# The output maximum writes its four columns side by side, and the scatter reads them in order

## The chip, the cores and the metric

One Trainium2 chip; the same program runs on 8 cores, each on 2 of the 16 images. The metric is the device time of the slowest core in microseconds (us), launch to end. In the profile PE is TensorE's matmuls, PEld its weight loads, DVE is VectorE, ACT ScalarE, POOL GpSimd, SP the queue of SyncE that only issues DMAs.

## What is computed

Two layers on x of shape (16, 64, 128, 128), all float32. Layer 0 takes a Hartley transform of each image, mixes the channels of the 20 x 20 lowest modes with a weight, transforms back, smooths over all four axes and sets the columns of the middle to zero. Layer 1 is a residual block on the result:

```python
out = _bn(x, bn0_g, bn0_b, bn0_m, bn0_v)
out = _conv3x3(out, w1)
out = _bn(out, bn1_g, bn1_b, bn1_m, bn1_v)
out = _prelu(out, prelu1_a)
out = _conv3x3(out, w2)
out = _bn(out, bn2_g, bn2_b, bn2_m, bn2_v)
out = out + x
out = _prelu(out, prelu2_a)
```

The last line is what the change touches: `where(x >= 0, x, a * x)` for each channel.

## The kernel before, in words

**Two halves.** Up to about 165 us a core streams its images' neighbourhood and the mixing weights from memory, splits each value into a rounded part and a remainder for TensorE's rounded float32 type, and reduces everything to modes. From then on it works in on-chip memory alone: the inverse transform, the two convolutions and the output.

**Groups.** Only 35 pairs of output columns have to be computed: the smoothed input is zero in the middle, and the output there repeats one column. Each image (b = 0, 1) is worked in nine groups (g = 0 to 8) of four column pairs. A tensor of a group has 128 partitions, which are 2 x 64: the column's parity in its pair (par) and the channel; along the partition lie the four pairs e and the 128 rows h. n = 9b + g numbers the groups from 0 to 17. Group 4 straddles the image's edge: its four pairs fall into one and two real ones, so its scatter has two parts.

**A group's steps in the second half**, in the order of their dependence:
- TensorE multiplies the group by the lifting table (`lift_rows`, L1106), ScalarE takes the negative part (`neg_lift`, L562), VectorE forms the first PReLU into `act_f` (`prelu1`, L808), GpSimd three of four differences for a fast convolution (`transform`, L363 and L365) and VectorE the fourth (`pair_sums`, L816), ScalarE and VectorE split it into `v_hi` (L581) and `v_lo` (L823).
- TensorE multiplies (`conv2`, L1120); ScalarE copies one half of the products out (`m12`, L592), GpSimd makes their sum and difference (`pq`, L373 and L374), and VectorE adds the other half out of TensorE's memory: `sum2`, L841, into `y2[:, n % 2]`, 512 elements for a partition, the pairs e one after the other, each with its 128 rows.
- VectorE's `final_sum` (L843 to L851) is the second PReLU: `max(y2 * A2, y2)`, into `y3[:, n % 2]`. It waits for `y2_ready` and, through `cols_out`, until the buffer's last readers are done.
- The scatter: `column_pieces` (L288 to L299) cuts `y3` into four pieces for each group, row half (0 to 63, 64 to 127) by parity, and each piece of 64 partitions and 4 x 64 elements goes to its place in `obuf`, the image as it will be stored. There a partition is a row half and a channel, and along it lie 64 rows of 128 columns. Three pieces are ScalarE's (`columns`, L563 to L569), one VectorE's (`columns`, L853 to L858); in the last group each engine has two. A piece multiplies by `SIGN2`, +1 or -1 for each channel.
- After the first image's last scatter GpSimd fills the columns of the middle (`fill`, L442) in four parts, and SP stores each part. The fills and stores of the second image are cut likewise; the fills are done in four later steps and the stores follow the last scatter.

The names in the profile differ a little: `y2` and `y3` are both shown as `y` (L841 and L851 write them), `v_hi` and `act_f` as themselves, `m12` as `m`.

**What sets the order.** Every engine's program is written out by hand: `step(b, g, more)` on each engine issues a fixed list for each group, and semaphores tie the lists together. On VectorE a step is: `lo(g+2)`, `prelu1(g+4)`, `columns(g-1)`, `sum2(g)`, `pair_sums(g+4)`, `final_sum(g)`. On ScalarE: `m12(g)`, `neg_lift(g+4)`, `zt_evac(g+5)`, `columns(g-1)`, `hi(g+3)`. On GpSimd: `sums_and_differences`, `fill` where one is due, `transform`. During the first image's steps the second image's inverse transform and first convolution (L1038, L1070) run between on TensorE. VectorE's `u_rest` (L797) prepares the input of that convolution.

The maximum and the scatter's source, as the pieces see it before:

```python
dve.scalar_tensor_tensor(y3[:, n % 2], y2[:, n % 2], A2, y2[:, n % 2], ALU.mult, ALU.max)
src = y3[par * C:(par + 1) * C, n % 2, q:q + ne * N].rearrange("p (e h) -> p e h", e=ne)[:, :, half * 64:half * 64 + 64]
dst = obuf[half * C:(half + 1) * C, b, :, w0 + par:w0 + par + 2 * ne - 1:2]
yield dst.rearrange("p h e -> p e h"), src, SIGN2[par * C:(par + 1) * C]
```

Of the kernel before, what the change touches and what calls it, by code (L numbers as in the profile page):

```python
# [6 lines left out]
ALU = mybir.AluOpType  # L7
# [5 lines left out]
CORES, IMAGES, C, N, K = 8, 16, 64, 128, 20  # L13
# [100 lines left out]
def conv_seq_kernel(nc, x, wmix, wconv, pcol, prow, fwd, f2tab, cblur, ytab, lift, rowfun, ident, out):  # L114
    with ExitStack() as ctx:
        def sem(name):
            return ctx.enter_context(nc.semaphore(name))

        def sb(name, shape, dt=F32, stack=ctx):
            return stack.enter_context(nc.sbuf_tensor(name, shape, dt))  # L120
# [58 lines left out]
        y2 = sb("y2", [128, 2, 512])  # L179
        y3 = sb("y3", [128, 2, 512])  # L180
# [71 lines left out]
        y3_ready = sem("y3_ready")  # L252
# [6 lines left out]
        SH0, B1, B2, C1, S0, SIGN2 = (coef[:, i:i + 1] for i in (1, 2, 3, 4, 9, 18))  # L259
        A2 = pcol_sb[:, 13:14]  # L260
# [27 lines left out]
        def column_pieces(n, pieces):  # L288

            b, g = n // G, n % G  # L290
            e = 4 * g + 1
            for e0, ne in [(e, 4)] if g != 4 else [(e, 1), (e + 2, 2)]:
                w0 = 2 * e0 + 92 if e0 < EPAD else 2 * (e0 - EPAD - 1)
                q = (e0 - e) * N
                for half, par in pieces:
                    src = y3[par * C:(par + 1) * C, n % 2, q:q + ne * N].rearrange(
                        "p (e h) -> p e h", e=ne)[:, :, half * 64:half * 64 + 64]
                    dst = obuf[half * C:(half + 1) * C, b, :, w0 + par:w0 + par + 2 * ne - 1:2]
                    yield dst.rearrange("p h e -> p e h"), src, SIGN2[par * C:(par + 1) * C]  # L299

        def store_rows(engine, b, t, rows):

# [153 lines left out]
        def _(act):  # L456
# [107 lines left out]
            def columns(n):  # L564

                act.wait_ge(y3_ready, n + 1)
                for dst, src, sign in column_pieces(n, SCATTERED_LAST_BY_ACT if n == B * G - 1 else SCATTERED_BY_ACT):
                    last = act.activation(dst, src, ACT.Copy, scale=sign)  # L568
                last.then_inc(cols_out[0], 1)  # L569
# [77 lines left out]
        def _(dve):  # L647
# [197 lines left out]
            def final_sum(b, g):  # L845
                n = G * b + g
                dve.wait_ge(y2_ready, n + 1)
                if n >= 2:
                    for written in cols_out:
                        dve.wait_ge(written, n - 1)  # L850
                dve.scalar_tensor_tensor(y3[:, n % 2], y2[:, n % 2], A2, y2[:, n % 2], ALU.mult, ALU.max).then_inc(y3_ready, 1)  # L851

            def columns(b, g):  # L853

                dve.wait_ge(y3_ready, G * b + g + 1)
                for dst, src, sign in column_pieces(G * b + g, SCATTERED_LAST_BY_DVE if G * b + g == B * G - 1 else SCATTERED_BY_DVE):
                    last = dve.tensor_scalar(dst, src, sign, None, ALU.mult)
                last.then_inc(cols_out[1], 1)  # L858

            def step(b, g, more):  # L860

                if 0 <= g + LO < more:
                    lo(b, g + LO)
                if g in (0, G):
                    yt_evac(b + g // G, TURN_Y_AT[0])
                elif g in TURN_Y_AT and more > G:
                    yt_evac(b + 1, TURN_Y_AT[g])
                if g + LA < more:
                    prelu1(b, g + LA)
                if g in YT_REST_AT and more > G:  # L870
                    yt_rest(b, YT_REST_AT[g])
                elif g == G - 1 and more > G:
                    yt_rest(b + 1, 0)
                if g > 0:
                    columns(b, g - 1)
                if g >= 0:
                    sum2(b, g)
                if g + LA < more:
                    pair_sums(b, g + LA)
                if g >= 0:  # L880
                    final_sum(b, g)
# [434 lines left out]
```

## Time and profile before

| what | value |
|---|---|
| median of 3 runs | 342.58 us (342.0 to 364.97) |
| the profiled execution, its own time | 342.61 us |
| its span on the slowest core (6 of 0 to 7) | 341.1 us (cores: 338.4 to 341.1) |
| busy in the span: PE, PEld | 291.4 us (85%), 279.3 us (82%) |
| busy: DVE, ACT, POOL | 241.7 us (71%), 213.1 us (62%), 110.7 us (32%) |

How to read the rows further below: times are in us from the span's start unless marked ns. A group of instructions is given by line, engine, operation, out<-in with partitions x elements, its count, and then busy us and mean ns of one. In brackets behind a row, or after a bar, stands the time for which the engine was idle before it and what ended that. The duration of an instruction on VectorE or GpSimd includes time in which it stood started but held up.

### The profile page before, as it was taken

What the parts mean: (1) busy time and instruction counts of PE and PEld (TensorE: products, weight loads), DVE (VectorE), ACT (ScalarE), POOL (GpSimd) and SP (SyncE); (2) the same over time, 40 slices, a digit from 0 to 9 for tenths busy, and PEclk for the clock granted to TensorE, in tenths of its full rate; (3) what the DMA queues carried; (4) which work ended last, traced back from release to release, by engine and by line L of the source; (5) the groups of instructions that cost most, each with busy time, mean ns of one, the idle gap of its engine ahead of it and who ended that gap; (6) DMA issues with size and microseconds to landing.
All of it is one profiled execution on the core that took longest, in us unless ns stands there. A gap on an engine that the chain in (4) does not pass through costs nothing.

```text
span 341.1 us, 6904 instructions; the slowest of 8 cores (338.4 to 341.1 us)
## 1 busy us (share of the span) xinstructions
PE 291.4 (85%) x2322; PEld 279.3 (82%) x2322; DVE 241.7 (71%) x349; ACT 213.1 (62%) x315; POOL 110.7 (32%) x124
## 2 busy tenths in 40 slices
PE   0799989999999999999978999999999998966500
PEld 0789889899999999899977889999999998866500
DVE  0579777888888788656566168997877797979600
ACT  2667676667767677101117568999988898756700
POOL 8000000000000000040883057564644479994400
PEclk9999999999999999999999999999999999979955
DMA  6999999999999999996000000000000036730087
GB/s 160 316 328 339 324 348 335 326 324 337 329 331 346 333 337 312 325 334 203 4 2 2 1 2 0 2 1 3 0 2 0 2 77 168 174 80 0 3 235 257
DMA packets 13402, 59.70 MB, mean 175 GB/s; under 512 B 1724, under 2 KB 2488, under 8 KB 12344
## 3 DMA queue, kind: packets, MB, share of 16 engines
q1 hardware_dynamic: 13048, 57.16, 51.9%
q10 hardware_dynamic: 320, 2.10, 1.9%
q8 instruction: 20, 0.33, 0.4%
q14 instruction: 14, 0.11, 0.2%
HBM read 50.87 MB, written 8.39 MB: 174 GB/s over the span
## 4 chain that ended last, share of the span: by engine, by line
PE 37%; DMA 30%; POOL 7%; DVE 7%; ACT 6%; issue 6%; SPq 2%; DVEq 0%; ACTq 0%; POOLq 0%
DMA ring<-in_x_dram 30%; PE bank L1120 7%; PE bank L994 7%; PE bank L1070 7%; PE bank L1038 3%; PE bank L1106 3%; PE bank L977 3%; DVE x_lo L711 3%; ACT x_hi L474 2%; PE bank L957 2%; ACT obuf L568 2%; POOL v_f L365 2%; PE bank L1145 2%; SPq L317 2%; PE bank L1082 1%
## 5 line engine op out<-in xcount | busy, mean ns | idle before, releaser
L711 DVE TENSOR_TENSOR x_lo<-ring,x_hi 128x1280 fp32r<-128x1280 f32 x64 | 95.0, 1489 | 19.0 <-ACT x_hi L474 17.9
L474 ACT ACTIVATE x_hi<-ring 128x1280 fp32r<-128x1280 f32 x64 | 81.6, 1276 | 41.2 <-DMA ring<-in_x_dram 40.9
L957 PE MATMUL bank<-x_hi,fwd_split 128*80 128x256 f32 x640 | 86.3, 285 | 16.2 <-ACT x_hi L474 16.0
L957 PEld LDWEIGHTS bank<-x_hi,fwd_split 128*80 128x80 f32 x640 | 77.5, 151 | 20.6 <-issue 20.2
L1120 PE MATMUL bank<-v_hi,w_hi 128*128 128x256 f32 x144 | 42.9, 298 | 9.1 <-DVE v_lo L823 5.5
L280 POOL TENSOR_TENSOR xx<-hbuf 64x40 f32<-64x40 f32 (+1 forms) x8 | 2.7, 338 | 141.9 <-ACT hbuf L484 139.0
L568 ACT ACTIVATE obuf<-y,coef 64x256 f32<-64x256 f32 (+2 forms) x59 | 41.2, 698 | 8.8 <-DVE y L851 8.3
L963 PE MATMUL bank<-x_lo,fwd_split 128*80 128x256 f32 x320 | 44.3, 284 | 0.0
L1120 PE MATMUL bank<-v_hi,w_lo 128*128 128x256 f32 x144 | 40.7, 282 | 0.0
L1120 PE MATMUL bank<-v_lo,w_hi 128*128 128x256 f32 x144 | 40.6, 282 | 0.0
L963 PEld LDWEIGHTS bank<-x_lo,fwd_split 128*80 128x80 f32 x320 | 37.3, 149 | 0.0
L1120 PEld LDWEIGHTS bank<-v_hi,w_hi 128*128 128x128 f32 x144 | 27.5, 191 | 10.5 <-issue 10.3
L363 POOL TENSOR_TENSOR v_f<-act_f 128x512 f32<-128x512 f32 x18 | 22.0, 1225 | 24.1 <-DVE act_f L808 24.1
L823 DVE TENSOR_TENSOR v_lo<-v_f,v_hi 128x1024 fp32r<-128x1024 f32 x18 | 26.8, 1491 | 1.4 <-ACT v_hi L581 1.0
L1120 PEld LDWEIGHTS bank<-v_lo,w_hi 128*128 128x128 f32 x144 | 27.6, 192 | 0.2
L373 POOL TENSOR_TENSOR pq<-m 128x256 f32<-128x256 f32 x18 | 17.6, 979 | 30.6 <-ACT m L592 30.1
L1120 PEld LDWEIGHTS bank<-v_hi,w_lo 128*128 128x128 f32 x144 | 27.4, 190 | 0.0
L808 DVE SCALAR_TENSOR_TENSOR act_f<-neg,coef,bank 128x512 f32<-128x512 f32 x18 | 13.3, 741 | 16.0 <-ACT neg L562 16.0
L994 PE MATMUL bank<-xx,ring 128*128 128x112 f32 x200 | 22.5, 275 | 0.0
L994 PEld LDWEIGHTS bank<-xx,ring 128*128 128x128 f32 x200 | 22.4, 192 | 0.0
L700 DVE COPY tbuf<-bank 128x160 f32<-128x160 f32 x32 | 14.4, 449 | 9.5 <-PE bank L938 9.5
L581 ACT ACTIVATE v_hi<-v_f 128x1024 fp32r<-128x1024 f32 x18 | 19.0, 1056 | 2.2 <-PE bank L1145 1.6
(126 smaller groups left out, 503.9 us busy)
## 6 DMA issues: line engine op xcount, KB each, us to landing
ring<-in_x_dram SPq DMA_DIRECT2D x64, 640.0 KB, 16.8
ring<-in_wmix_dram SPq DMA_DIRECT2D x10, 640.0 KB, 19.6
out_dram<-obuf SPq DMA_DIRECT2D x12, 512.0 KB, 5.7
out_dram<-obuf ACTq DMA_DIRECT2D x4, 512.0 KB, 11.0
w_f<-in_wconv_dram SPq DMA_DIRECT2D x1, 768.0 KB
f_sb<-in_f2tab_dram SPq DMA_DIRECT2D x1, 487.0 KB, 19.2
prow_sb<-in_prow_dram SPq DMA_DIRECT2D x1, 320.0 KB, 18.1
fwd_sb<-in_fwd_dram SPq DMA_DIRECT2D x1, 220.0 KB, 3.0
```

The source lines that it names most:

```text
L363: pool.tensor_tensor(v[:, :, 0:4:3, :], a[:, :, 0:N].rearrange("p e (h s) -> p e s h", s=2), a[:, :, 2:2 + N].rearrange("p e (h s) -> p e ...
L373: pool.tensor_tensor(pq[:, :, 0], m12[:, :, 0], m12[:, :, 1], ALU.add)
L474: act.activation(x_hi[:, n % 2, part], ring[:, n % XR, part], ACT.Copy).then_inc(x_hi_ready, 1)
L568: last = act.activation(dst, src, ACT.Copy, scale=sign)
L581: last = act.activation(v_hi[:, at:at + 4], v_f[:, (G * b + j) % AR], ACT.Copy)
L711: dve.tensor_tensor(x_lo[:, n % 2, part], ring[:, n % XR, part], x_hi[:, n % 2, part].bitcast(F32), ALU.subtract).then_inc(x_lo_ready, 1)
L823: last = dve.tensor_tensor(v_lo[:, at:at + 4], v_f[:, n % AR], v_hi[:, at:at + 4].bitcast(F32), ALU.subtract)
L957: pe.matmul(full, fwd_split[:, t, i * NF:i * NF + BF], x_hi[:, n % 2, i * XW:(i + 1) * XW], start=i + t == 0, stop=False)
L963: last = pe.matmul(full, fwd_split[:, 0, i * NF:i * NF + BF], x_lo[:, n % 2, i * XW:(i + 1) * XW], start=False, stop=i == BI - 1)
L994: last = pe.matmul(flat[:, at:at + MIX_WIDE], ring[:, n % XR, m * 128:(m + 1) * 128], xx[cut][:, x_at:x_at + MIX_WIDE], start=True, stop=True)
L1070: last = pe.matmul(bank[:, z_bank(b, n), 0:12 * NP], w[:, 2 * kh + t, :], v[:, 12 * k + t:12 * k + t + 12, :], start=m == 0, stop=m == len ...
L1120: last = pe.matmul(halves[m], w[:, 2 * m + t, :], v[:, at:at + 4, m, :], start=t == 0 and k == 0 and m == ms[0], stop=t == 1 and k == 2 an ...
```

## The change

No instruction is added, left out or moved on any engine; three access patterns are turned round. `final_sum` reads `y2` as before and writes the four columns of a row h next to each other, so `y3` is ordered by row first and column pair second. Neighbours in the order of writing are four elements, 16 bytes, apart. `column_pieces` reads a row half of `y3` in order, 64 rows of four (group 4: one and two of the four), and writes in the same order: four columns of a row, 8 bytes apart, and then the next row, 512 bytes on. Before, it read 64 rows of a pair in order and wrote them 512 bytes apart, one pair after the other.

```diff
@@ column_pieces
                 w0 = 2 * e0 + 92 if e0 < EPAD else 2 * (e0 - EPAD - 1)
-                q = (e0 - e) * N
                 for half, par in pieces:
-                    src = y3[par * C:(par + 1) * C, n % 2, q:q + ne * N].rearrange(
-                        "p (e h) -> p e h", e=ne)[:, :, half * 64:half * 64 + 64]
+                    src = y3[par * C:(par + 1) * C, n % 2].rearrange(
+                        "p (h e) -> p h e", e=4)[:, half * 64:half * 64 + 64, e0 - e:e0 - e + ne]
                     dst = obuf[half * C:(half + 1) * C, b, :, w0 + par:w0 + par + 2 * ne - 1:2]
-                    yield dst.rearrange("p h e -> p e h"), src, SIGN2[par * C:(par + 1) * C]
+                    yield dst, src, SIGN2[par * C:(par + 1) * C]
@@ final_sum
-                dve.scalar_tensor_tensor(y3[:, n % 2], y2[:, n % 2], A2, y2[:, n % 2], ALU.mult, ALU.max).then_inc(y3_ready, 1)
+                y = y2[:, n % 2].rearrange("p (e h) -> p e h", e=4)
+                dve.scalar_tensor_tensor(y3[:, n % 2].rearrange("p (h e) -> p e h", e=4), y, A2, y,
+                                         ALU.mult, ALU.max).then_inc(y3_ready, 1)
```

## Rows read from the trace of the kernel before

**Rows 1.** Three stretches: start:end length, then us busy of PE, PEld, DVE, ACT, POOL.
```profile
213.00:276.00 63.00, 62.88 (x484) 60.52 (x483) 52.31 (x73) 57.52 (x101) 32.78 (x36) 1.00 0.01 1
276.00:304.00 28.00, 23.32 (x184) 22.63 (x183) 24.43 (x26) 22.22 (x35) 26.84 (x25) 0.96 0.63 152
304.00:324.00 20.00, 12.17 (x92) 11.50 (x90) 16.41 (x21) 13.45 (x21) 11.03 (x12) 0.97 0.00 1
```

**Rows 2.** Chain of waits that ended last, from 275 us: start, us, what.
```profile
275.39 0.77 ACT obuf L568
...
277.33 1.50 POOL v_f L363
...
304.04 1.09 DVE y L851
...
313.73 0.94 PE bank L1120 x6
```

**Rows 3.** Timeline of GpSimd, hand-over and one period: start, us, instruction, idle before.
```profile
276.35 1.02 POOL L442 COPY obuf<-obuf 128x928 f32<-128x928 f32 x1 [1.29 <-ACT obuf L568]
...
290.09 1.24 POOL L363 TENSOR_TENSOR v_f<-act_f 128x512 f32<-128x512 f32 x1
...
291.29 1.06 POOL L365 TENSOR_TENSOR v_f<-act_f 128x256 f32<-128x256 f32 x1
...
292.31 1.71 POOL L373 TENSOR_TENSOR pq<-m 128x256 f32<-128x256 f32 x1
...
295.75 1.23 POOL L363 TENSOR_TENSOR v_f<-act_f 128x512 f32<-128x512 f32 x1
```

**Rows 4.** Timeline of VectorE in the same places and at 225 us.
```profile
225.25 0.78 DVE L797 TENSOR_TENSOR u_lo<-u,u_hi 128x588 fp32r<-128x588 f32 x1
...
275.04 0.46 DVE L857 TENSOR_SCALAR obuf<-y,coef 64x256 f32<-64x256 f32 x1
...
290.34 1.54 DVE L851 SCALAR_TENSOR_TENSOR y<-y,pcol_sb 128x512 f32<-128x512 f32 x1
...
294.12 0.85 DVE L857 TENSOR_SCALAR obuf<-y,coef 64x256 f32<-64x256 f32 x1
```

**Rows 5.** The maximum's own line: ns shortest/median/longest, first and last start.
```profile
L851 DVE SCALAR_TENSOR_TENSOR y<-y,pcol_sb x18: 739/750/1548, 215.9 to 321.9; 128x512 f32<-128x512 f32 x18
```

**Rows 6.** VectorE by line and shape: count | busy us, mean ns of one | idle before.
```profile
L841 DVE TENSOR_TENSOR y<-pq,bank 128x512 f32<-128x512 f32 x18 | 12.4, 688 | 7.1 <-POOL pq L374 4.8 <-PE bank L1145 2.0
...
L785 DVE TENSOR_SCALAR yr<-bank,coef 128x476 f32<-128x476 f32 x4 | 4.4, 1103 | 0.6 <-ACT u L515 0.5
...
L828 DVE COPY yt<-bank 126x512 f32<-126x512 f32 x6 | 4.1, 683 | 1.2 <-PE bank L1097 1.2
...
L776 DVE COPY ring<-bank 128x384 f32<-128x384 f32 x2 | 1.1, 549 | 0.4 <-PE bank L1014 0.4
...
L679 DVE TENSOR_SCALAR inv<-inv 128x259 f32<-128x259 f32 x1 | 0.3, 296 | 0.1
```

**Rows 7.** ScalarE by line and shape, same columns.
```profile
L568 ACT ACTIVATE obuf<-y,coef 64x256 f32<-64x256 f32 x47 | 35.5, 756 | 6.0 <-DVE y L851 5.6
...
L581 ACT ACTIVATE v_hi<-v_f 128x1024 fp32r<-128x1024 f32 x18 | 19.0, 1056 | 2.2 <-PE bank L1145 1.6 <-POOL v_f L365 0.3
...
L583 ACT ACTIVATE v_hi<-v_f 128x256 fp32r<-128x256 f32 x6 | 2.4, 402 | 0.0
...
L539 ACT ACTIVATE z<-bank,coef 128x12 f32<-128x12 f32 x6 | 1.6, 275 | 1.5 <-PE bank L1070 1.5
```

**Rows 8.** Timeline of ScalarE: the hand-over's scatter, the last evacuation and scatter.
```profile
273.86 2.29 ACT L568 ACTIVATE obuf<-y,coef 64x256 f32<-64x256 f32 x3
...
318.31 0.60 ACT L592 ACTIVATE m<-bank 128x512 f32<-128x512 f32 x1
...
322.76 1.45 ACT L568 ACTIVATE obuf<-y,coef 64x256 f32<-64x256 f32 x2 [1.02 <-DVE y L851]
```

**Rows 9.** Timeline of TensorE: first matmul of the second image's first convolution.
```profile
227.17 0.39 PE L1070 MATMUL bank<-u_hi,w_hi 128*128 128x504 f32 x1
```

## The prediction, made before the changed kernel ran

> **What bounds the kernel now.** I read the stretches first, then the chain of waits, the timelines of the engines it names, and last the groups by line and shape, for prices. Before 213 us none of the changed instructions runs: the first maximum starts at 215.9 us [rows 5]. What follows splits into three stretches with three different limits [rows 1].
>
> From 213 to 276 us (nine groups of the first image, with the second image's preparation between) TensorE is busy for 62.88 of 63.00 us; VectorE for 52.31 and ScalarE for 57.52. TensorE sets the pace, and what gets cheaper or dearer on the other two is hidden as long as they stay ahead of it. From 276 to 304 us TensorE has gaps (23.32 of 28.00) and GpSimd has none to speak of (26.84). The chain changes over there: at 275.39 us it lies on ScalarE's scatter, at 277.33 us on GpSimd, at 304.04 us on the maximum itself, at 313.73 us on TensorE [rows 2]. GpSimd's timeline shows why it is full: its 256-element sum at 292.31 us takes 1.71 us, its next one 0.73 by the same engine when VectorE is quiet; and the maximum that VectorE starts at 290.34 us lasts 1.54 us against a shortest of 0.739 [rows 3 to 5]. Each spends time inside the other's instructions. Read together, GpSimd's L363 at 290.09 us, the maximum, GpSimd's L365 at 291.29 us, VectorE's L823 and GpSimd's L373 at 292.31 us run one after the other, and the period (L363 to L363) is 5.66 us. A longer maximum there lengthens the period. From 304 us on no engine is full; one group's steps wait for each other until the last scatter, at 322.76 + 1.45 = 324.2 us [rows 8], and then stores fill the rest of the span of 341.1, which the change doesn't touch.
>
> **The change part by part.** No instruction is added, removed or moved: 18 maxima, 59 scatter pieces on ScalarE and 21 on VectorE stay where they are. What changes is the step in memory between one element and the next.
>
> The maximum (18 times) still reads in order, but writes 16 bytes apart instead of 4. No row shows a 16-byte step. Below it: the sum at L841 writes 8 bytes apart, and 512 elements take 688 ns, against 683 for the contiguous copy at L828, so 8 bytes cost nothing [rows 6]. Above it: L785 writes 168 bytes apart. Contiguous copies of 512 and 384 elements take 683 and 549 ns, 1.05 ns an element, so 476 elements would take 645; a per-partition operand adds 51 (the maximum's shortest 739 less 688); L785 takes 1103, so 407 ns more, 0.855 ns for each of 476 elements [rows 5, 6]. The maximum therefore costs between 0 and 0.855 x 512 = 0.44 us more. I take 0.44: the large steps cost about one more cycle of a 1.05 ns pace, like a step function and not a slope, and 16 bytes are already four elements apart, while 8 bytes leave every second element in place.
>
> Here a rule speaks against the change. The Trainium skill (SBUF — State Buffer, Specifications (TRN2)) gives the memory 16-byte cachelines and wants at least two hits in a line for full bandwidth. By it a 16-byte step opens a new line for each element and pays, where an 8-byte step does not; the sum by it is the forecast's +2.0 us, and without it the second case's -1.3 us. L841's free 8-byte step agrees with it; no run here shows 16 bytes.
>
> The scatter now writes four columns 8 bytes apart and then jumps 512 bytes to the next row, where it wrote every element 512 bytes after the last. ScalarE's piece of 256 elements takes 756 ns [rows 7]. Contiguous: 1056 ns for 1024 and 402 for 256 give 0.852 ns an element; a per-partition operand and the fixed part come to 275 - 12 x 0.852 = 265 ns, so 483 in all. The excess is 273 ns. At worst all of it stays, at best all goes; I take it that the three 8-byte steps in four are free, as in L841, and the one jump pays as before: 483 + 68 = 551, a gain of 0.205 us a piece. VectorE's piece takes 0.46 us where nothing is in its way (275.04 us [rows 4]); L679, contiguous, 259 elements, takes 0.296 [rows 6]. By the same quarter it becomes 0.335, a gain of 0.12 (bounds 0 and 0.17).
>
> What of this lies on the path:
> - 213 to 276 us: nothing. Nine maxima add 9 x 0.44 = 4.0 us to VectorE, which has 63.00 - 52.31 = 10.7 free; ScalarE gets lighter. The tightest place is early: VectorE's L797 ends at 225.25 + 0.78 = 226.03 us and TensorE's first matmul on its result starts at 227.17 us [rows 4, 9], 1.14 us of cover. Two maxima stand before it: 2 x 0.44 - 0.12 = 0.76. It holds; beyond 1.14 TensorE would wait.
> - The hand-over: GpSimd's fill at 276.35 us waits for both scatters of the first image's last group [rows 3]. ScalarE's ends at 273.86 + 2.29 = 276.15 us [rows 8] and would end 3 x 0.205 = 0.62 earlier, at 275.53. VectorE's ends at 275.50 us; with that group's maximum longer and its piece shorter it ends at 275.50 + 0.44 - 0.12 = 275.82. VectorE is now the later one, and the fill gains 276.15 - 275.82 = 0.33 us, not 0.62.
> - 276 to 304 us: four maxima, in series with GpSimd: 4 x 0.44 = +1.76. Two of VectorE's pieces hold up a GpSimd fill (as at 294.12 us [rows 4]): -0.24. ScalarE waits for the maximum here, so its gain is idle time.
> - 304 to 324 us: the maxima at 304.04 and 309.46 us stand ahead of VectorE's L823, which TensorE waits for until 313.73 us: +0.88, less 0.06 for one shorter piece. Then TensorE, ScalarE's evacuation at 318.31 us, GpSimd, the last maximum (+0.44) and the last scatter, two pieces on ScalarE from 322.76 us [rows 8]: -0.41.
>
> Sum: seven maxima 3.08, less 0.33, 0.24, 0.06 and 0.41: +2.04 us. The profiled execution took 342.61 us in all, its span 341.1; the median of the runs shown is 342.58, so no correction. 342.6 + 2.0 = 344.6 us. A measurement of this kernel can tell about 2% from no change, here 6.85 us; the forecast is within it.
>
> **The rivals.**
> Second case, the 16-byte step is free, like the 8-byte one. For it: the only step measured below 16 is free. Against: every large one costs. Then the hand-over gains ScalarE's whole 0.62 (VectorE is done at 275.38 us), and 0.24, 0.06 and 0.41 follow: -1.33, 341.3 us, faster than before by 0.4%.
>
> Third case, the change doesn't make the scatter faster: the jump of 512 bytes decides, or something else than the write step made it slow. For it: no ScalarE row has an 8-byte write step. Against: VectorE's row has one. Then the seven maxima's 3.08 stand alone, and the scatter before the evacuation at 318.31 us, which follows it without a gap, ends about 0.4 us late: +3.5, 346.1 us.
>
> Fourth case, slower by over 2%: VectorE's maximum becomes so long that it leaves the cover of the first stretch. With x for its extra time, seven maxima cost 7x; the hand-over x - 0.77; the early place 2x - 0.12 - 1.14 once x is above 0.63; the scatter gives back 0.71. At x = 1.0 that is 7.0 + 0.23 + 0.74 - 0.71 = 7.3 us, 349.9 us; the 2% is passed from x = 0.96 on, 1.9 ns for each element, more than twice what the 168-byte step costs. For it: VectorE and GpSimd lengthen each other, so a longer maximum may cost more than itself. Against: no step in rows 6 or 7 comes near that price.
>
> **How the numbers follow.** Forecast 0.60, second case 0.26, third 0.10, fourth 0.04. The forecast's own range is 343.6 to 345.7 us (x from 0.3 to 0.6). The range for all, 340.8 to 346.3, takes in the second and the third case and leaves out their tails and the fourth, some 0.15 together. Only the fourth passes 2% on the slow side (0.04); on the fast side even the second with all bounds at their best (scatter contiguous, -2) does not, and 0.01 is left for what I overlook. Within 2%: 0.95.
>
> **What would show it.** In the changed kernel's profile the maximum's shortest should be near 1.18 us (0.74 in the second case); ScalarE's 256-element piece 0.55 us (0.76 in the third), VectorE's undisturbed piece 0.34. TensorE should stay full to 276 us, with its matmul at 227.17 us unmoved; the fill should start at 276.0 us and wait for VectorE, not ScalarE; GpSimd's period should grow from 5.66 to about 6.0 us; the last scatter should start late and take about 1.0 us. The forecast is wrong if the maximum stays at 0.74, if TensorE's first gap comes before 276 us, or if the period doesn't follow the maximum.

## The result, and the profile after

The changed kernel took 345.51 us, the median of 8 runs, against 342.60 us of the kernel before, also 8: a ratio of 1.0071 with a 95% interval of 1.0042 to 1.0100. Two of the runs before (361.71 and 364.97 us) and one after (364.0) fell in a slower state that both kernels show; the ratio leaves them out, and the medians of the others are 342.47 and 345.02 us, 2.55 apart. That is 0.7% more time, a difference that this comparison shows, and well inside the 2% that was called no change. The forecast was 344.6 us. The profiled execution took 344.77 us, its span on the slowest core (core 1) is 343.1.

**The stretches.** Here are the three stretches of [rows 1] in the changed kernel, the last one to 326 us because the end has moved. Columns as there, and behind the busy times the granted clock of TensorE, the share of the DMA engines and GB/s.

```profile
213.00:276.00 63.00, 62.72 (x480) 60.05 (x479) 53.90 (x71) 53.66 (x102) 31.63 (x36) 1.00 0.01 1
276.00:304.00 28.00, 22.74 (x178) 22.04 (x178) 24.30 (x28) 20.84 (x34) 26.57 (x24) 0.96 0.64 152
304.00:326.00 22.00, 14.69 (x101) 14.02 (x100) 17.64 (x20) 9.86 (x19) 12.73 (x14) 0.89 0.00 1
```

The limits are the same: TensorE is nearly full in the first stretch, GpSimd in the second, nobody in the third. VectorE has become busier (53.90 for 52.31), ScalarE idler (53.66 for 57.52). New is the clock in the third stretch, 0.89 for 0.97 before.

**The prices.** The maximum's own line (shortest/median/longest in ns), and the scatter on ScalarE and on VectorE by shape (busy us, mean ns of one):

```profile
L851 DVE SCALAR_TENSOR_TENSOR y<-y,pcol_sb x18: 1125/1168/1956, 216.0 to 324.9; 128x512 f32<-128x512 f32 x18
```
```profile
L567 ACT ACTIVATE obuf<-y,coef 64x256 f32<-64x256 f32 x47 | 27.5, 585 | 9.1 <-DVE y L851 8.6
...
L567 ACT ACTIVATE obuf<-y,coef 64x128 f32<-64x128 f32 x6 | 2.5, 410 | 0.1
...
L858 DVE TENSOR_SCALAR obuf<-y,coef 64x256 f32<-64x256 f32 x17 | 9.8, 575 | 0.8
```

The shortest maximum went from 739 [rows 5] to 1125 ns, +0.386 us or 0.75 ns for each of 512 elements. ScalarE's piece went from 756 [rows 7] to 585 ns. Over the whole kernel ScalarE's scatter became 47 x 0.171 = 8.0 us cheaper and 18 maxima at least 6.9 us dearer. As a balance of work it is a small gain; as time it is a loss, since the first stands where ScalarE waits anyway and the second on the path.

**VectorE** in the places of [rows 4]:

```profile
226.23 1.14 DVE L796 TENSOR_TENSOR u_lo<-u,u_hi 128x588 fp32r<-128x588 f32 x1
...
273.12 1.71 DVE L822 TENSOR_TENSOR v_lo<-v_f,v_hi 128x1024 fp32r<-128x1024 f32 x1
...
276.12 0.36 DVE L858 TENSOR_SCALAR obuf<-y,coef 64x256 f32<-64x256 f32 x1
...
291.05 1.95 DVE L851 SCALAR_TENSOR_TENSOR y<-y,pcol_sb 128x512 f32<-128x512 f32 x1
```

An undisturbed piece takes 0.36 us for 0.46, and a maximum that overlaps GpSimd 1.95 for 1.54. The early place: L796 (line 797 before) now ends at 226.23 + 1.14 = 227.37 us, where TensorE's matmul on its result started at 227.17 [rows 9]. It starts at 227.52 now:

```profile
227.52 0.47 PE L1071 MATMUL bank<-u_hi,w_hi 128*128 128x504 f32 x1
```

**GpSimd** at the early place, at the hand-over and over one period, the answer to [rows 3]:

```profile
226.01 0.74 POOL L373 TENSOR_TENSOR pq<-m 128x256 f32<-128x256 f32 x1
...
272.88 0.87 POOL L372 TENSOR_TENSOR pq<-m 128x256 f32<-128x256 f32 x1 [1.26 <-ACT m L591]
273.71 1.73 POOL L373 TENSOR_TENSOR pq<-m 128x256 f32<-128x256 f32 x1
276.61 0.96 POOL L441 COPY obuf<-obuf 128x928 f32<-128x928 f32 x1 [1.18 <-DVE obuf L858]
...
290.81 1.23 POOL L362 TENSOR_TENSOR v_f<-act_f 128x512 f32<-128x512 f32 x1
292.00 1.33 POOL L364 TENSOR_TENSOR v_f<-act_f 128x256 f32<-128x256 f32 x1
293.29 1.71 POOL L372 TENSOR_TENSOR pq<-m 128x256 f32<-128x256 f32 x1
...
296.69 1.23 POOL L362 TENSOR_TENSOR v_f<-act_f 128x512 f32<-128x512 f32 x1
```

The fill waits for VectorE where it waited for ScalarE, but at 276.61 us, and not earlier than before (276.35). The period is 296.69 - 290.81 = 5.88 us for 5.66.

**ScalarE** at the hand-over, one group later, and at the end [rows 8]:

```profile
272.10 0.58 ACT L591 ACTIVATE m<-bank 128x512 f32<-128x512 f32 x1
...
274.22 1.59 ACT L567 ACTIVATE obuf<-y,coef 64x256 f32<-64x256 f32 x3
...
279.82 1.99 ACT L567 ACTIVATE obuf<-y,coef 64x256 f32<-64x256 f32 x3 [0.52 <-DVE y L851]
...
321.46 0.60 ACT L591 ACTIVATE m<-bank 128x512 f32<-128x512 f32 x1 [2.05 <-PE bank L1121]
...
326.14 1.03 ACT L567 ACTIVATE obuf<-y,coef 64x256 f32<-64x256 f32 x2 [1.97 <-DVE y L851]
```

The scatter has two prices: 1.59 / 3 = 0.53 us a piece here (group 8 of the first image), 1.99 / 3 = 0.66 one group later (group 0 of the second). The last one takes 1.03 us for 1.45.

**The chain that ended last**, its end, and TensorE's clock over the same place, first on core 1, the slowest, then on core 7:

```profile
313.26 1.98 DVE v_lo L822
315.24 0.14 issue
315.38 3.81 PE bank L1121 x18
...
324.92 1.14 DVE y L851
```
```profile
314.00:316.00 2.00, 0.62 (x3) 0.65 (x4) 1.94 (x3) 0.00 (x0) 0.15 (x1) 0.79 0.00 0
316.00:318.00 2.00, 2.00 (x11) 2.00 (x11) 1.65 (x3) 0.77 (x2) 0.05 (x1) 0.50 0.00 0
318.00:320.00 2.00, 2.00 (x17) 2.00 (x16) 0.20 (x1) 1.39 (x3) 2.00 (x3) 0.85 0.00 0
```
```profile
314.00:316.00 2.00, 2.00 (x19) 2.00 (x18) 1.68 (x2) 1.14 (x3) 1.11 (x2) 1.00 0.00 0
316.00:318.00 2.00, 2.00 (x19) 2.00 (x18) 0.69 (x1) 1.41 (x3) 1.48 (x2) 1.00 0.03 8
```

Core 1 was granted 0.50, the 1.2 GHz level, just when 18 matmuls on the chain could start after a wait; they took 3.81 us. Core 7 ran the same 18 at 1.00, in 2.36 us.

**The path without the clock.** So the cores have to be compared where the clock is alike. For each kernel I took a core whose granted clock is 1.00 from 312 to 320 us (core 7 in both executions here), and read the starts of the 1st, 9th, 14th and 18th maximum and the end of ScalarE's last scatter. The kernels of the experiments stand in the same table; all in us.

| kernel | core | 1st to 9th | 9th to 14th | 14th to 18th | 18th to scatter's end | sum | against before |
|---|---|---|---|---|---|---|---|
| before | 7 | 56.00 | 31.21 | 18.10 | 2.29 | 107.60 | |
| after | 7 | 56.18 | 32.18 | 18.95 | 2.25 | 109.56 | +1.96 |
| maximum alone | 2 | 56.03 | 32.43 | 19.39 | 2.72 | 110.57 | +2.97 |
| scatter alone | 0 | 55.93 | 31.32 | 18.22 | 2.32 | 107.79 | +0.19 |
| maximum, reads apart | 1 | 56.36 | 32.53 | 18.74 | 2.32 | 109.95 | +2.35 |
| first image alone | 2 | 56.16 | 31.17 | 18.05 | 2.31 | 107.69 | +0.09 |
| second image alone | 5 | 55.98 | 32.28 | 18.97 | 2.25 | 109.48 | +1.88 |
| shifted by 8 bytes | 7 | 56.15 | 31.84 | 19.04 | 2.51 | 109.54 | +1.94 |
| two columns | 2 | 55.79 | 30.75 | 18.01 | 1.99 | 106.54 | -1.06 |

The change costs 1.96 us on such a core. Other cores of this kind agree: the kernel before has 107.59 on core 1 and 107.62 on core 5, the changed one 109.60 to 109.62 on cores 0, 2 and 3, two columns has 106.51 on core 1. One doesn't, core 6 of the kernel before, the slowest of its execution, with 108.30. What is longer there is not TensorE's work: VectorE's short L816 before the 14th maximum takes 1.35 us (from 302.76 us), where core 7 takes 0.42 (from 303.19 us). On both cores GpSimd's L363 starts 0.02 us after it (302.78 and 303.21 us); what decides which of the two is held up is not shown. Core 1 of the changed kernel, again the slowest, loses the same 0.93 us (its gap from the 13th to the 14th maximum is 8.31 us, core 7's 7.38).

So the slowest cores of the two profiled executions differ by more than 1.96: from the first maximum to the last scatter's end 108.30 us on core 6 before and 111.22 on core 1 after, 2.92 us. The 0.93 is in both. From the 14th to the 18th maximum core 1 takes 19.68 us for core 7's 18.95, 0.73 more, where its clock falls on the path; core 6 takes 17.87 for 18.10, 0.23 less. (Their spans differ by 2.0 only, as what follows the last scatter took about a microsecond less in this execution.)

### The profile page after: what moved, and what is told of

Read it like the earlier page. It is cut to its first block, busy times and chain, and to the rows that moved or that the text cites. A ratio compares the mean times of both kernels' runs of the same rounds, so it can differ in the third digit from the quotient of the medians.

```text
span 343.1 us, 6904 instructions; the slowest of 8 cores (340.1 to 343.1 us)
## 1 busy us (share of the span) xinstructions
PE 293.5 (86%) x2322; PEld 280.7 (82%) x2322; DVE 245.7 (72%) x349; ACT 205.2 (60%) x315; POOL 111.0 (32%) x124
## 4 chain that ended last, share of the span: by engine, by line
PE 36%; DMA 31%; DVE 9%; POOL 7%; issue 6%; ACT 4%; SPq 2%; POOLq 0%; DVEq 0%; ACTq 0%
DMA ring<-in_x_dram 31%; PE bank L1121 8%; PE bank L1071 7%; PE bank L995 7%; DVE x_lo L710 3%; PE bank L978 3%; PE bank L1107 3%; PE bank L1039 3%; ACT x_hi L473 2%; POOL v_f L364 2%; PE bank L1146 2%; SPq L316 2%; POOL pq L372 1%; PE bank L1083 1%; POOL v_f L362 1%
## 5 line engine op out<-in xcount | busy, mean ns | idle before, releaser
L1121 PE MATMUL bank<-v_hi,w_hi 128*128 128x256 f32 x144 | 43.9, 305 | 10.3 <-DVE v_lo L822 7.0
L1121 PE MATMUL bank<-v_lo,w_hi 128*128 128x256 f32 x144 | 41.5, 288 | 0.0
L1121 PE MATMUL bank<-v_hi,w_lo 128*128 128x256 f32 x144 | 41.5, 288 | 0.0
L567 ACT ACTIVATE obuf<-y,coef 64x256 f32<-64x256 f32 (+2 forms) x59 | 32.4, 550 | 12.2 <-DVE y L851 11.6
L1121 PEld LDWEIGHTS bank<-v_hi,w_hi 128*128 128x128 f32 x144 | 28.6, 198 | 11.8 <-issue 11.5
L1121 PEld LDWEIGHTS bank<-v_lo,w_hi 128*128 128x128 f32 x144 | 28.6, 199 | 0.2
L1121 PEld LDWEIGHTS bank<-v_hi,w_lo 128*128 128x128 f32 x144 | 28.4, 197 | 0.0
L822 DVE TENSOR_TENSOR v_lo<-v_f,v_hi 128x1024 fp32r<-128x1024 f32 x18 | 26.4, 1466 | 0.6 <-ACT v_hi L580 0.6
L851 DVE SCALAR_TENSOR_TENSOR y<-y,pcol_sb 128x512 f32<-128x512 f32 x18 | 25.3, 1406 | 1.3 <-DVE y L840 1.3
```

What stands on the lines that cost most here:

```text
L822: last = dve.tensor_tensor(v_lo[:, at:at + 4], v_f[:, n % AR], v_hi[:, at:at + 4].bitcast(F32), ALU.subtract)
L851: dve.scalar_tensor_tensor(y3[:, n % 2].rearrange("p (h e) -> p e h", e=4), y, A2, y, ALU.mult, ALU.max).then_inc(y3_ready, 1)
L1121: last = pe.matmul(halves[m], w[:, 2 * m + t, :], v[:, at:at + 4, m, :], start=t == 0 and k == 0 and m == ms[0], stop=t == 1 and k == 2 an ...
```

## The experiments

The diffs of the second and of the last are against the kernel before, the other five against the changed one; `...` marks what is left out.

**The maximum alone.** The maximum writes 16 bytes apart; the scatter keeps its old order of writing and so reads 16 bytes apart.

```diff
-                    yield dst, src, SIGN2[par * C:(par + 1) * C]
+                    yield dst.rearrange("p h e -> p e h"), src.rearrange("p h e -> p e h"), SIGN2[par * C:(par + 1) * C]
```

> Only the maximum's half of the change: it writes the four columns side by side (16 bytes apart in the order of writing), the scatter keeps its old order of writing (512 bytes apart) and so reads 16 bytes apart. Theory A (the step on the write side sets the price): the maximum's shortest stays at 1.12 to 1.13 us as in the changed kernel, ScalarE's 256-element piece goes back to 0.75 to 0.76 and VectorE's undisturbed one to 0.46; the time is the prediction's third case, 3.0 to 3.5 us above before, 345.6 to 346.1. Theory B (the scatter was slow by what it read, not by what it wrote): ScalarE's piece takes another time than 0.756, above it if 16 bytes between reads cost something.

It took 346.14 us, ratio 1.0089 (1.0057 to 1.0122). By the line, and by shape on ScalarE:

```profile
L851 DVE SCALAR_TENSOR_TENSOR y<-y,pcol_sb x18: 1125/1343/1964, 215.8 to 325.1; 128x512 f32<-128x512 f32 x18
```
```profile
L567 ACT ACTIVATE obuf<-y,coef 64x256 f32<-64x256 f32 x47 | 36.2, 770 | 7.3 <-DVE y L851 6.8
```

The maximum's price is that of its write step, whatever the scatter does. A scatter that both reads 16 and writes 512 bytes apart takes 770 ns, hardly more than one that only writes apart (756 [rows 7]): the two steps are not paid twice. The time is the prediction's third case (346.1); on the path it is +2.97 us in the table, for that case's +3.5.

**The scatter alone.** The maximum stays; the scatter writes row by row, and reads each row's four columns 512 bytes apart.

```diff
-                q = (e0 - e) * N
...
-                    src = y3[par * C:(par + 1) * C, n % 2, q:q + ne * N].rearrange(
-                        "p (e h) -> p e h", e=ne)[:, :, half * 64:half * 64 + 64]
+                    src = y3[par * C:(par + 1) * C, n % 2].rearrange(
+                        "p (e h) -> p h e", e=4)[:, half * 64:half * 64 + 64, e0 - e:e0 - e + ne]
...
-                    yield dst.rearrange("p h e -> p e h"), src, SIGN2[par * C:(par + 1) * C]
+                    yield dst, src, SIGN2[par * C:(par + 1) * C]
```

> Only the scatter's half: the maximum writes in order as before, the scatter writes four columns of a row 8 bytes apart as in the changed kernel, and therefore reads its four columns 512 bytes apart. Theory A (only the write side counts): the maximum 0.74 us, ScalarE's piece 0.52 to 0.66 as in the changed kernel, VectorE's undisturbed 0.35 to 0.41, and the time is the prediction's second case, 1.3 us below before, 341.3. Theory B (reads that jump cost as much as writes that jump): ScalarE's piece stays at 0.75 or grows, VectorE's at 0.46, and the time is that of before, 342.6, within 0.5.

It took 343.73 us, ratio 1.0026 (1.0006 to 1.0046), so no gain but a small loss. Of it the table shows 0.19 us on the path; on the slowest core, 6, the 14th to the 18th maximum takes 20.59 us for 18.22, with the clock at 0.50 from 312 to 318 us. ScalarE's pieces by shape:

```profile
L567 ACT ACTIVATE obuf<-y,coef 64x256 f32<-64x256 f32 x47 | 35.8, 761 | 5.3 <-DVE y L850 4.9
L567 ACT ACTIVATE obuf<-y,coef 64x128 f32<-64x128 f32 x6 | 2.6, 431 | 0.1
```

Reading four columns in turn costs as much (761) as writing them apart did (756). The group of two columns, though, takes 431 ns, beside 410 in the changed kernel, where it reads two neighbours and then the next two, 16 bytes on: two places read in turn are almost free. The price sits on reads as on writes; to turn the order round at one end only moves it to the other.

**The maximum with its reads apart.** The same turn of the order, but the maximum reads 512 bytes apart and writes contiguously; the scatter is the changed kernel's.

```diff
-                y = y2[:, n % 2].rearrange("p (e h) -> p e h", e=4)
-                dve.scalar_tensor_tensor(y3[:, n % 2].rearrange("p (h e) -> p e h", e=4), y, A2, y,
+                y = y2[:, n % 2].rearrange("p (e h) -> p h e", e=4)
+                dve.scalar_tensor_tensor(y3[:, n % 2].rearrange("p (h e) -> p h e", e=4), y, A2, y,
```

> The scatter of the changed kernel, and a maximum that goes through its elements in the order of y3: it writes in order and reads its four columns 512 bytes apart from y2. Theory A (only the write side counts): the maximum 0.74 us, the scatter as in the changed kernel, 341.3 us, 1.3 below before. Theory B (reads that jump cost as well): the maximum 1.12 us or more, and the time that of the changed kernel, 344.6 to 345.5, or above.

It took 344.27 us, ratio 1.0033 (1.0010 to 1.0057), and the maximum is no cheaper:

```profile
L851 DVE SCALAR_TENSOR_TENSOR y<-y,pcol_sb x18: 1194/1408/1955, 215.8 to 324.4; 128x512 f32<-128x512 f32 x18
```

Its shortest is 1194 - 739 = 455 ns over the contiguous one, by reads alone; both of its inputs are `y2`, so both are read apart, and what one of them costs is not shown. In the table it costs the path 2.35 us, more than the change, although the kernel's median time is lower; the table compares one core of one execution, the median the slowest core of each run, in whose profile the clock falls on the path on one core only. Which of the two kernels is faster I leave open.

**One image at a time.** Two kernels: the change only in the nine groups of the first image, and only in those of the second. The first one's maximum is shown; its scatter follows the same condition, and the second kernel has the condition turned round.

```diff
...
+                if n < G:
+                    y = y2[:, n % 2].rearrange("p (e h) -> p e h", e=4)
+                    dve.scalar_tensor_tensor(y3[:, n % 2].rearrange("p (h e) -> p e h", e=4), y, A2, y,
+                                             ALU.mult, ALU.max).then_inc(y3_ready, 1)
+                else:
+                    dve.scalar_tensor_tensor(y3[:, n % 2], y2[:, n % 2], A2, y2[:, n % 2],
+                                             ALU.mult, ALU.max).then_inc(y3_ready, 1)
```

> The change in the first image's nine groups alone (n below 9); the second image's groups keep the old orders. The prediction's account: nothing is paid up to 276 us since TensorE sets the pace, the hand-over gains about 0.3 us, the rest is as before: 342.3 us, between 341.9 and 342.9. The rival account (VectorE's longer maximum is paid wherever it runs, half of the maxima, half of the loss): 1.0 to 1.5 us above before, 343.6 to 344.1.

> The change in the second image's nine groups alone (n from 9 on); the first image's groups keep the old orders. The prediction's account: all of the loss and the last scatter's gain are here, only the hand-over's 0.3 us are missing: 2.4 us above before, 345.0 us, and no different from the changed kernel within 0.7. The rival account (paid wherever a maximum runs, half of the loss): 1.0 to 1.5 us above before, 343.6 to 344.1.

The first took 342.95 us, ratio 1.0002 (0.9979 to 1.0025); the second 344.84 us, 1.0069 (1.0046 to 1.0092). The whole price is paid in the second image, as the stretches said: 0.09 and 1.88 us in the table, 1.96 with both. The first image's maxima are as much dearer as the second's (1140 ns and more); they cost next to nothing there because TensorE is the limit.

**Shifted by 8 bytes.** Two prices of one instruction ask for a reason. Counted from the start of `obuf`, the four columns of a row begin 8 bytes past a multiple of 16 in groups 0 to 3 of each image and at a multiple in groups 5 to 8 (line 293 gives their place). Here the output tile lies 8 bytes further on.

```diff
-        obuf = sb("obuf", [128, B, C, N])
+        obuf_room = sb("obuf_room", [128, B * C * N + 2])
+        obuf = obuf_room[:, 2:].rearrange("p (b h w) -> p b h w", b=B, h=C)
```

> The changed kernel with obuf 8 bytes further on in memory. In the changed kernel ScalarE's 256-element piece takes 0.66 us in groups 0 to 3 of each image and 0.52 in groups 5 to 8; the first begin their four columns 8 bytes past a multiple of 16 bytes, the last at a multiple. Theory A (what counts is how many writes fall into one 16-byte line): the two swap, 0.52 in groups 0 to 3 and 0.66 in groups 5 to 8; the last scatter gets 0.28 us longer and so does the time, 345.8 us or about 0.3 above the changed kernel. Theory B (the place in the program makes the difference, by what runs beside it): no swap, time as the changed kernel.

It took 345.27 us, ratio 1.0074 (1.0052 to 1.0097), no different from the change. The 0.3 us more that were expected did not come: the last scatter takes 1.28 us for 1.03, but the 9th to the 14th maximum takes 31.84 us for 32.18. And the prices have changed places, as these two of ScalarE's rows show, which answer to those of 274.22 and 279.82 us above:

```profile
274.43 2.00 ACT L568 ACTIVATE obuf_room<-y,coef 64x256 f32<-64x256 f32 x3
...
279.82 1.61 ACT L568 ACTIVATE obuf_room<-y,coef 64x256 f32<-64x256 f32 x3
```

So it is the place in memory, on a grid of 16 bytes, and not the group. From the grid, pairs of columns share 16 bytes and nothing is paid to speak of: 0.53 us against the 0.483 that the prediction worked out for contiguous writes. From 8 bytes off it, two columns in four stand alone in theirs, and half the excess of 0.273 us should remain: 0.483 + 0.137 = 0.62 as an estimate, 0.66 measured.

The same kernel tells something of the hand-over. VectorE's rows there, then GpSimd's:

```profile
272.39 1.20 DVE L852 SCALAR_TENSOR_TENSOR y<-y,pcol_sb 128x512 f32<-128x512 f32 x1
273.38 1.25 DVE L823 TENSOR_TENSOR v_lo<-v_f,v_hi 128x1024 fp32r<-128x1024 f32 x1
...
275.92 0.42 DVE L859 TENSOR_SCALAR obuf_room<-y,coef 64x256 f32<-64x256 f32 x1
```
```profile
273.45 1.78 POOL L373 TENSOR_TENSOR pq<-m 128x256 f32<-128x256 f32 x1 [1.63 <-ACT m L592]
...
276.62 0.96 POOL L442 COPY obuf_room<-obuf_room 128x928 f32<-128x928 f32 x1 [0.69 <-ACT obuf_room L568]
```

With the slower scatter ScalarE copies m later after the maximum's start, GpSimd starts its sum after VectorE's L823 (L822 in the changed kernel) and not ahead of it, and L823 takes 1.25 us instead of 1.71. VectorE's piece ends 276.34 - 272.39 = 3.95 us after the start of the maximum; in the changed kernel it is 4.35. The fill now waits for ScalarE and starts 276.62 - 272.39 = 4.23 us after that maximum, in the changed kernel 4.48, in the kernel before 4.47.

**Two columns at a time.** If pairs are what counts and two places read in turn are almost free, the scatter can go two columns at a time over the old layout, and the maximum stays as it was.

```diff
+                    q2 = min(ne, 2)
...
-                    yield dst.rearrange("p h e -> p e h"), src, SIGN2[par * C:(par + 1) * C]
+                    yield (dst.rearrange("p h (a q) -> p a h q", q=q2), src.rearrange("p (a q) h -> p a h q", q=q2),
+                           SIGN2[par * C:(par + 1) * C])
```

> The kernel before, with one thing changed: the scatter goes through its piece two columns at a time, row by row (two writes 8 bytes apart, then the next row; it reads from two places 512 bytes apart in turn), where the kernel before went one column at a time. The maximum is that of the kernel before. In the scatter-only run a piece of two columns read from two places took 0.43 us against 0.54 before, though one of four columns read from four places took 0.76. Theory A (a jump costs when neither the last access nor the one before was in the same 16 bytes; two places in turn are kept apart for nothing): ScalarE's 256-element piece 0.50 to 0.55 us in groups 5 to 8, where the two columns share 16 bytes, and 0.65 to 0.78 in groups 0 to 3, where they don't; maximum 0.74; the time is the prediction's second case, 341.3 us, faster than before by 1.3. Theory B (reads from several places pay whatever their number): piece 0.75, time as before, 342.6.

It took 342.26 us, ratio 0.9996 (0.9978 to 1.0013): faster than the change, and not to be told from the kernel before; the 341.3 us that were expected did not come. Its maximum, and ScalarE's rows at the hand-over, one group later, and at the end:

```profile
L853 DVE SCALAR_TENSOR_TENSOR y<-y,pcol_sb x18: 739/752/1552, 215.7 to 321.6; 128x512 f32<-128x512 f32 x18
```
```profile
273.58 1.73 ACT L570 ACTIVATE obuf<-y,coef 64x256 f32<-64x256 f32 x3
278.56 2.27 ACT L570 ACTIVATE obuf<-y,coef 64x256 f32<-64x256 f32 x3
...
322.44 1.14 ACT L570 ACTIVATE obuf<-y,coef 64x256 f32<-64x256 f32 x2 [2.03 <-DVE y L853]
```

A piece takes 0.58 us where a pair shares 16 bytes and 0.76, the old price, where it doesn't; the maximum pays nothing. The table has it 1.06 us below the kernel before. The slowest core doesn't show that: on cores 0, 4, 5 and 7 of its profiled execution the granted clock falls to 0.50 or 0.51 within 312 to 318 us, and there the stretch from the 14th to the 18th maximum takes 19.36 to 19.56 us instead of 18.01.

## Why the prediction came out, step by step

The sum of +2.04 us has its counterpart in the table: +1.96. It is made of terms that did not all hold, and that it fits so well is in part luck.

**The maximum: right in kind, too large in size.** 16 bytes apart pays where 8 bytes were free, and the first experiment ties the price to the write step alone. I took 0.855 ns an element from the 168-byte row; it is 0.75, and 0.386 us for the instruction instead of 0.44. On the path it counts less still, since VectorE's next instruction starts before the last one ends: from the maximum's start to the next start it is 223.65 to 224.31 us before and 224.29 to 225.28 after, 0.66 and 0.99, so 0.33 each. The Trainium skill (SBUF — State Buffer, Specifications (TRN2)) says 16-byte cachelines that want two hits or more, with a penalty for each cross to a new line. The trace agrees with 739 ns at two hits or more in a line and 1125 at one, and with the 16-byte grid of the shifted kernel (0.53 and 0.66 us). It differs where ScalarE reads two places in turn: there each read crosses to another line, and the piece takes 431 ns for 410.

**The first stretch: the early cover did not hold.** I had 1.14 us of cover and a need of 0.76. The need was larger: L796 itself took 1.14 us instead of 0.78, and GpSimd's sum of 226.01 us starts ahead of it and reaches into it. And the cover was smaller, as TensorE starts 227.52 - 227.37 = 0.15 us after the end of what it waits for, which I had not counted. TensorE's matmul came 0.31 us late (the first maximum started 0.04 us later too); 0.18 of it is left in the table at the 9th maximum. TensorE's first gap did come before 276 us, which the prediction had named as a sign of being wrong. The image experiment shows that this is nearly all that the first image costs.

**The hand-over: this step failed.** VectorE became the later one, as said, but the fill gained nothing: 4.49 us from the 9th maximum's start before and 4.48 after, on core 7, where 0.33 was to be gained. The step moved VectorE's end by the price of the instructions on it and left the others' starts where they were. These are the rows of the kernel before:

```profile
272.43 0.58 ACT L592 ACTIVATE m<-bank 128x512 f32<-128x512 f32 x1
272.54 1.21 DVE L823 TENSOR_TENSOR v_lo<-v_f,v_hi 128x1024 fp32r<-128x1024 f32 x1
...
273.21 1.14 POOL L373 TENSOR_TENSOR pq<-m 128x256 f32<-128x256 f32 x1 [1.93 <-ACT m L592]
```

A faster scatter lets ScalarE's copy of m start earlier (272.10 for 272.43 us), GpSimd's sums follow it, and they now start (272.88 us) ahead of VectorE's L822 (273.12 us), which takes 1.71 us, 0.50 more than before, while GpSimd's second sum takes 1.73 us. The Trainium skill (SBUF — State Buffer, Who interferes with whom) has VectorE and GpSimd share a pair of memory ports that one holds at a time. These two rows (1.71 and 1.73 us) agree. In the shifted kernel, where ScalarE is late again, L823 takes 1.25 us and VectorE ends 3.95 us after the maximum's start; the step had said 3.94 (275.82 less 271.88). There the fill does gain 0.26 us (4.23 on core 7, too). That the collision took the gain is thus shown by a kernel that changes little but the scatter's speed at this place.

**276 to 304 us: right in mechanism, too large.** GpSimd stays the limit and its period follows the maximum: 5.66 to 5.88 us, not to 6.0. GpSimd's own rows say where the 0.22 comes from: from L364, which overlaps the maximum, to the next sum it is 1.29 us for 1.02 (293.29 - 292.00 and 292.31 - 291.29), +0.27 for a maximum that is 0.41 longer there (1.95 for 1.54), and the rest of the period gets 0.05 shorter. From the fill to the 14th maximum core 7 has 26.72 us before and 27.70 after, +0.98 where I had +1.52.

**304 us to the end.** From the 14th to the 18th maximum +0.85 us, for the +0.82 of the sum; the last maximum and the last scatter together -0.04, for +0.03. The scatter took the 1.03 us that was expected. That four maxima at 0.33 and not two at 0.44 make the 0.85 is likely (the four gaps change by +0.25, +0.33, +0.41 and -0.14 us) but not tested.

So the hand-over's missing 0.33 and the first stretch's 0.18 were made up by the maximum's smaller price on the path (0.54 less from 276 to 304 us): the errors cancel, and the total fits better than its parts.

**The scatter: right on average.** 0.585 us against 0.551. The rule behind it, three free steps and one paid, is wrong: next to none is paid from the grid, about two in four off it.

**The clock, which no step had.** On the slowest core of the changed kernel it costs 0.73 us on the path, enough to get from +1.96 to the 2.55 between the medians; whether it does so in the other runs is not shown, as only one execution of each kernel has rows. On the changed kernel's cores 1, 4, 5 and 6 the clock falls within 312 to 318 us, where matmuls wait on the path; before, on core 4 alone. Whether the change has a part in that stays open: each profile is one execution, and the kernel with two columns, whose maximum is untouched, has four such cores as well.

Of the rivals, the second case falls with the maximum's 1125 ns. The third is what the maximum alone gives. The fourth's early place was real: 0.31 us where at its price it would have been 0.74.

## What to carry to other kernels

Before an access pattern is turned round, ask which side pays for it: the same strides at the other end of the pipeline cost the same, so the turn is worth something only where the paying engine has time, and the first and second image of this kernel give opposite answers. Look for an order that serves both sides (here pairs within 16 bytes, and no more than two places read in turn). Where two engines lengthen each other's instructions, a step that makes a third one faster can move them into or out of each other's way; here a sum of durations missed the hand-over by 0.33 us for that reason.

## What the hardware showed that was not expected

- Jumping reads pay like jumping writes: on ScalarE 761 ns a piece with reads 512 bytes apart (writes in fours, 8 bytes apart), 756 with writes 512 bytes apart, 770 with both (reads 16 bytes apart); on VectorE 1194 ns with both inputs read 512 bytes apart, 1125 with writes 16 bytes apart, 739 with neither.
- Two places read in turn cost next to nothing (431 ns for 410), four cost the whole price.
- What counts is not only the step but the start on a 16-byte grid: with the same 8-byte step 0.53 us a piece from the grid and 0.66 off it.
- TensorE's granted clock falls to 0.50 for some microseconds somewhere between 300 and 322 us on nearly every core of these executions. Where matmuls on the path stand there, the 14th to the 18th maximum takes from 0.6 us (core 4 of the kernel before) to 2.4 us (core 6 of the scatter alone) longer, and so it can hide a gain of 1 us from the slowest core's time.
